# Issuing subC's residual load from ScalarE's DMA queue instead of SyncE's

**Trace summary.** The page is one execution under the profiler, slowest core; times in us unless marked ns, Lnnn a source line. Parts: engine busy times, 40 slices in busy tenths (PEclk is TensorE's granted clock), DMA queues, the critical chain, the costliest instruction groups (busy, mean ns, idle before and its releaser), DMA issues.

```text
span 7291.6 us, 103566 instructions; the slowest of 8 cores (7176.4 to 7291.6 us)
## 1 busy us (share of the span) xinstructions
PE 4532.4 (62%) x35758; PEld 3165.7 (43%) x35758; DVE 2680.1 (37%) x7918; ACT 1678.2 (23%) x2871; POOL 803.5 (11%) x693
## 2 busy tenths in 40 slices
PE   3735989898988989875552333566666675333131
PEld 2622858585765858572221121333235564221010
DVE  1235020202112020201237776344322265667566
ACT  0100636363553637350001221000000000111111
POOL 2102010101011010100110111111000000111111
PEclk7556888898988989897775555677777686555555
DMA  7142000000000000025551222322100102422433
GB/s 99 33 120 27 9 9 10 9 10 10 9 10 7 13 9 10 5 42 106 116 108 24 47 47 58 61 29 41 27 35 12 48 1 52 90 69 48 98 70 81
DMA packets 393619, 311.16 MB, mean 43 GB/s; under 512 B 75391, under 2 KB 365184, under 8 KB 393120
## 3 DMA queue, kind: packets, MB, share of 16 engines
q0 software_dynamic: 156064, 108.98, 11.3%
q1 hardware_dynamic: 203776, 162.01, 7.7%
q10 hardware_dynamic: 33280, 33.56, 1.6%
HBM read 266.57 MB, written 113.34 MB: 52 GB/s over the span
## 4 chain that ended last, share of the span: by engine, by line
PE 54%; DVE 18%; DMA 13%; issue 8%; POOL 6%; ACT 1%; DVEq 0%; SPq 0%; POOLq 0%; ACTq 0%
PE psA L796 6%; PE psA L817 6%; PE psB L796 6%; PE psB L817 6%; PE psB L1253 3%; POOL SCB L735 3%; PE psB L1387 3%; DMA SCB<-xres 3%; DMA xres<-SCR 3%; PE psA L700 3%; PE psA L1357 2%; PE psB L1635 2%; DMA SCB<-xT 2%; PE psB L744 2%; PE psA L1614 2%
## 5 line engine op out<-in xcount | busy, mean ns | idle before, releaser
L807 ACT ACTIVATE BIG<-psA,negC 128x512 bf16<-128x512 f32 x1024 | 704.9, 688 | 591.6 <-PE psA L796 580.4
L817 PE MATMUL psA<-BIG 128*128 128x257 bf16 x4096 | 805.3, 279 | 0.0
L817 PE MATMUL psB<-BIG 128*128 128x257 bf16 x4096 | 803.5, 279 | 0.0
L807 ACT ACTIVATE BIG<-psB,negC 128x512 bf16<-128x512 f32 x1024 | 699.7, 683 | 2.1 <-PE psB L796 0.7
L837 DVE RECIPROCAL RCt<-psA 128x1 f32<-128x1 f32 x128 | 15.0, 158 | 1745.7 <-PE psA L817 1719.0
L796 PE MATMUL psA<-BIG 128*128 128x256 bf16 x4096 | 638.4, 280 | 1.7 <-PE psA L722 1.7
L796 PE MATMUL psB<-BIG 128*128 128x256 bf16 x4096 | 636.1, 279 | 0.0
L735 POOL TENSOR_TENSOR SCB<-BIG 128x512 bf16<-128x512 bf16 x256 | 260.6, 1039 | 2083.9 <-DVE BIG L707 1838.0
L433 PE MATMUL psA<-WA,onesc_b 128*1 128x256 bf16 x768 | 151.5, 368 | 519.0 <-ACT WA L1166 454.9
L796 PEld LDWEIGHTS psA<-BIG 128*128 128x128 bf16 x4096 | 410.6, 100 | 64.2 <-issue 5.5
L796 PEld LDWEIGHTS psB<-BIG 128*128 128x128 bf16 x4096 | 408.7, 100 | 59.2 <-issue 0.4
(11 more groups left out here) (303 smaller groups left out, 7033.7 us busy)
## 6 DMA issues: line engine op xcount, KB each, us to landing
xres<-SCR SPq DMA_DIRECT2D x32, 1024.0 KB
SCB<-xres POOLq DMA_DIRECT2D x64, 512.0 KB, 8.7
SCR<-xres SPq DMA_DIRECT2D x32, 1024.0 KB
SCB<-xT POOLq DMA_DIRECT2D x32, 512.0 KB, 7.6
ottok<-WA SPq DMA_DIRECT2D x128, 128.0 KB
SCR<-xT ACTq DMA_DIRECT2D x16, 1024.0 KB, 8.4
xres<-SCR POOLq DMA_DIRECT2D x16, 1024.0 KB, 9.9
SCR<-xres ACTq DMA_DIRECT2D x16, 1024.0 KB, 5.6
```

The costliest lines, as they stand in the source:

```text
L807: gg("act", (lambda bank=bank, dst=dst: lambda e: e.activation(dst, bank, AF.Exp, bias=negC[:], scale=0.0625))(), reads=[bank, negC[:]], w ...
L817: ins = e.matmul(psm[:, 1024 + u * 512:1024 + u * 512 + 257], src[:, u * 128:(u + 1) * 128], VV[:, kc * 257:(kc + 1) * 257], start=(kc == ...
```

**Timings so far.**

| | before |
|---|---|
| time, median of 2 runs | 7522.99 us |
| the two runs | 7661.95 us, 7384.02 us |
| the profiled execution's own time | 7293.17 us |
| its span, slowest core (core 6) | 7291.6 us |
| spans of the 8 cores | 7176.4 to 7291.6 us |
| mean granted TensorE clock, dies 0 and 1 | 0.734, 0.735 |
| PE, DVE, ACT, POOL busy | 62%, 37%, 23%, 11% |

**Computes.**

```python
x = x + attention(_layernorm(x), ...)
x = x + ffn(_layernorm(x), ...)      # FFN 1
x = x + scan(_layernorm(x), ...)
x = x + ffn(_layernorm(x), ...)      # FFN 2
```

```python
cluster_idx = argmax(calibrate(xf @ cluster_sigs.T))
tile_idx = cluster_idx * 8 + argmax(selected tile gates)
comp = tanh(gelu(xf @ compress_w1 + b1) @ compress_w2 + b2)
mag = small spline of comp with the weights of tile_idx
y = xf + mag * directions[tile_idx] * output_scale
return layernorm(y) * norm_gamma + norm_beta
```

**Change tried.** The load of W in subC is issued by ScalarE (`act`) in place of SyncE. The place in the order of emission, behind the copy of MRS, the data, the buffer and the size stay.

```diff
-                dma_sp(W.rearrange("p (f n) -> p f n", f=8),
-                       xres.rearrange("(f p) n -> p f n", p=128)
-                       [:, :, b * BLK:(b + 1) * BLK])
+                wsrc = xres.rearrange("(f p) n -> p f n", p=128)[
+                    :, :, b * BLK:(b + 1) * BLK]
+                gg("act", (lambda W=W, wsrc=wsrc: lambda e: e.dma_start(
+                    out=W.rearrange("p (f n) -> p f n", f=8), in_=wsrc))(),
+                   reads=[wsrc], writes=[W], dma=True)
```

**Predicted.** The prediction took a serial chain on VectorE (subB's small operations, then subC's passes over W) as the bound. It added 100 us for ten pairs and 15 us for copies to 7523 us, and predicted 7630 us, range 7420 to 7750.

**Effect.** New time over old: 1.0101, so slower.

The changed kernel is slower: the ratio of its time to that of before is 1.0101, 95% interval 1.0077 to 1.0126, less than 2% but clear of 1. The median of its 11 runs is 7629.38 us, that of 10 runs of before 7499.15 us. The profiled executions took 7293.17 us before and 7327.68 us after.

A forecast was written before the change was run, and what follows sets the result against it.

The forecast's parts named there:

- The mechanism: subC's W loads: issued only after both MRS copies and subB's ScalarE work, delaying VectorE's subtracts 10 us for each pair.
- The count of pairs: Pairs that follow a subB and so lose time: seven in the first FFN, three in the second, 100 us together.
- The size of a pair: subC after subB: second load lands 10.5 us after issue, subtracts take 2.4 us, so 10 us lost for each pair.
- both rows that the estimate was made from: W loads before the change, where subC follows subC: 5.2 us with the queue its own, 7.3 us beside a store.
- the sum: Whole kernel: 100 us for ten pairs plus 15 us for the copies, +115 us, 1.5% of 7523.
- The term for the copies: Second FFN, subC after subC: two xout copies no longer stand behind the second load; 3 us on five pairs, 15 us.
- The way to no loss: Both loads of a pair land within 5.6 us, SyncE's copies and row loads give back the rest; time stays 7520 us.

**Why the prediction was right, and which term was too large.**

**The main cause.** The kernel lost 1.0% (ratio 1.0101, interval 1.0077 to 1.0126) because the residual load lost its head start, not because it changed queues. SyncE had only to wait for the store that frees the buffer: the store issued at 3966.24 took 9.3 us, the loads were issued at 3975.63, and that was 22.9 us before the copy of the normalisation rows, during the routing part (subB) of the next pair. ScalarE takes its stream in order and came to the load only behind that part's work and both copies. Each pair of blocks in the first FFN then took 96.16 to 96.55 us on the eight cores instead of 89.05 to 89.81. With the load on ScalarE's queue but early in its stream, a pair took 89.0 us and the run 7239.75 us (before, same chip: 7247.24 and 7248.17). With it on SyncE's queue but held back until the copies were made, a pair took 96.64 to 97.27 us. With it 3.7 us earlier on ScalarE's queue, a pair took 3.6 us less. This shows the cause for the first FFN, 47 of the 76 us that core 1 lost. In the second, three pairs lose their head start in the same way; the rest of what it lost stays open (below).

**The mechanism was right.** The prediction said that the load would stand behind both copies, that its whole latency would then lie open in front of VectorE's first subtract, and that nothing would fill it, as VectorE takes its work in order. The trace of core 1 shows VectorE's idle time there at 288.6 us after, against 212.4 us before, with every one of the ten waits that had ended with ScalarE's copy now ending with the load. The count of pairs, seven in the first FFN and three in the second, was right.

**The size of a pair was too large.** The prediction put 10 us on each of ten pairs, from an estimate that the second load lands 10.5 us after the issue. In the changed kernel the first load was issued at 3951.00, 0.1 us after the second copy's start and not at its end, and the subtracts started at 3956.80 and 3959.73, that is 5.8 and 8.7 us later. In both rows that the estimate was made from a load ran without its twin, as the two were issued 12.4 us apart; two loads issued together overlap, and the second costs 2.9 us more and not 5. One row was also misread: 6758.45 is the issue of the output copies. The load was issued at 6758.0, and its subtract started 5.7 us and not 5.2 us later. The subtracts of a block take 2.8 us, not 2.4. The pair's subtracts ended 13.3 us after the first copy's start (3949.17 + 13.3 = 3962.5) and not 6.1 us (3998.50 to 4004.64), so 7.2 us were lost there. The period of a pair grew by about 6.9 us, mean of the cores. On core 1 the parts add up thus:

| core 1 | before | after | grown by |
|---|---|---|---|
| FFN 1, first to last pair's copy (7 pairs open) | 578.5 us | 625.6 us | 47.1 us |
| FFN 2, first copy to end | 602.8 us | 629.9 us | 27.1 us |
| the rest of the span | 6068.8 us | 6070.6 us | 1.8 us |
| span | 7250.1 us | 7326.1 us | 76.0 us |

Core 1 lost less in FFN 2 than most. On the mean of the eight cores FFN 1 grew by 48.6 us (576.8 to 625.4), FFN 2 by 38.3 us (599.9 to 638.2), the rest shrank by 13.1 us, and the span grew by 73.8 us. Of the 38.3 us about 25 belong to the three pairs that follow a subB. The other 13 are not explained, and with the load early on ScalarE's queue FFN 2 still took 622.7 us.

**That the median came out at the forecast is luck.** The median of 7629.38 us lies beside the forecast of 7630. But the sum was 7523 + 115 = 7638, and the loss that the ratio shows is 74 us and not 115, while the two medians differ by 130 us. What the forecast can claim is the direction, the range and the mechanism; its sum was some 55% too large.

**The term for the copies had a false reason.** The prediction put 3 us on each of five pairs where one subC follows another, because the output copies no longer queue behind the load. Those pairs grew by 0.7 us on core 1 and by 2.8 us on the mean of the cores (71.0 to 73.8 us). But with the load back on SyncE's queue, ahead of the output copies, though held back behind the copies of the normalisation rows, they took 73.3 us, nearly as long. So the order in one queue doesn't protect the load, and that the number was near is luck too; what made these pairs longer stays open (last section).

**The way to no loss didn't come.** It asked that both loads of a pair land within 5.6 us and that a freed SyncE give the rest back. The subtracts started 5.8 and 8.7 us after the issue. SyncE did get free, but that gave nothing back: in the traces of before and after none of the waits listed for the output stores ends with an output copy.

The Trainium skill says in "DMA: Bandwidth & Descriptors", section "Issuing engines are not separate DMA queues", that transfers issued from different engines run on the same 16 DMA engines, and that several issuers only save the sequencer's time of issue. The runs agree within 0.6 us: with the load behind both copies, a pair took 96.3 us by ScalarE's queue and 96.9 us by SyncE's, where the load was issued 2.3 us and not 1.8 us behind the first copy.

**What to carry to other kernels.**

Whether a load is a prefetch is not seen from its place in the code: it starts early only if everything ahead of it in its issuing engine's stream is done early. Before moving a load to another engine, look up in the trace when it was issued and what it was released by, then find its new neighbour in the other stream: the loss is the latency minus what slack is left, for each time round. If a compute engine must issue a load, put it where the buffer has just come free and in front of work that waits for others anyway (here 18 us ahead of the copy, which cost nothing in the first FFN), and not at the place where the data are needed.

**What the hardware showed that was not expected.**

**The same loads took longer in FFN 2, and why is open.** Where subC follows subC in FFN 2, a pair of blocks took 70 to 72 us before, by core. After, it took 71.2 to 72.9 us on cores 0 to 3 and 74.4 to 76.4 us on cores 4 to 7. With the load early on ScalarE's queue it took 74 to 76 us on all cores, and with the load late on SyncE's 72.4 to 74.3 us. One reading is that a core's loads are slowed by its neighbour (0 and 1, 2 and 3, 4 and 5, 6 and 7) when both are at this place together. At the second pair's first subtract, neighbours were 27 to 30 us apart before. After, they were 27 to 31 us apart on cores 0 to 3, but 20 us on 4 and 5 and 11 us on 6 and 7; with the load early on ScalarE's queue they were 20 to 21 us apart. But these distances are between times that each core's trace counts from its own first instruction, and nothing shows that neighbours start together. The subtracts of after on core 4, in the timeline:

```profile
6703.62 2.77 DVE L1154 TENSOR_TENSOR SCR<-SCR,WA 128x256 f32<-128x256 f32 x8 [12.76 <-DMA SCR<-xres]
6719.65 2.77 DVE L1154 TENSOR_TENSOR SCR<-SCR,WA 128x256 f32<-128x256 f32 x8 [13.26 <-DMA SCR<-xres]
```

and of before on the same core:

```profile
6645.10 2.77 DVE L1152 TENSOR_TENSOR SCR<-SCR,WA 128x256 f32<-128x256 f32 x8 [13.46 <-DMA SCR<-xres]
6656.15 2.77 DVE L1152 TENSOR_TENSOR SCR<-SCR,WA 128x256 f32<-128x256 f32 x8 [8.27 <-DMA SCR<-xres]
```

The second subtract waited 13.26 us where it had waited 8.27. No experiment set the distance between cores, and with the load late on SyncE's queue they were 19 to 21 us apart at a smaller cost than with the early load. So the neighbour as cause is not shown. The Trainium skill states in "HBM Reference", section "Specifications (TRN2)", that the two cores of a memory domain share its bandwidth, which would fit; no run here tells the memory from another shared part, or shows that either is the cause.

**A load's price beside its twin is small.** With two 1 MB loads issued within 1 us of each other, the subtracts that wait for them started 5.8 and 8.7 us after the issue. In FFN 2 before, where the two are issued 12.4 us apart, each subtract started 7.3 us (beside a store) and 5.7 us after its own load's issue.
